# Keys and queries side by side in one tile of three places, in a row-tiled attention

### Which function is being tuned?

```python
q, k, v = split(layernorm(x) @ Wq.T + bq), split(ctx @ Wk.T + bk), split(ctx @ Wv.T + bv)
scores = where(mask, lowest, q @ k.T / sqrt(8))          # per sequence and head
x = x + tanh(g_xattn) * (merge(softmax(scores) @ v) @ Wo.T + bo)
n = layernorm(x)
w = normalised(max(softmax(n @ Wg + bg) - 0.125 * sigmoid(n @ Wt + bt), 0))   # 8 experts
x = x + tanh(g_ffn) * sum_e w[e] * (gelu(n @ W1[e] + b1[e]) @ W2[e] + b2[e])
```

### What does the change do?

Keys and queries go into one tile `kq_st` with three places (g % 3) for the two tiles of two places. Each place holds key and query columns of a row side by side. The four split results lie in one tile in the order low K, high Q, high K, low Q, so that two stores of neighbouring parts, besides two stores of the high parts, take the place of six, and four loads that of eight. In SP's turn the mask is loaded a group earlier and before the stacks, the stacks are loaded before the maxima of the first sequence, and the stores of the low parts follow those of the high parts. The first group's low stores are issued by ScalarE, six weight loads are moved behind the first stack loads, the second context load is moved forward, and the idle products of TensorE that run before the first scores are cut and spread. `headsT` and `x_biased` have one place for two. All else that is not shown is renaming of the same operands, and the first weight splits of ScalarE and VectorE stand later in their order.

```diff
-        k_st = sa("k_st", [P, 2, SLABS, GT], F32R)
-        q_st = sa("q_st", [P, 2, SLABS, GT], F32R)
-        kq_high = sa("kq_high", [P, 2, 2, GT], F32R)
-        kq_low = sa("kq_low", [P, 2, 2, GT], F32R)
+        kq_st = sa("kq_st", [P, 3, SLABS, 2, GT], F32R)
+
+        kq_parts = sa("kq_parts", [P, 2, 4, GT], F32R)
...
-        kq_dram = nc.dram_tensor("kq_scratch", (NG, 2, ROWS * 24, SLABS * GT), F32)
+        kq_dram = nc.dram_tensor("kq_scratch", (NG, ROWS * 24, SLABS * 2 * GT), F32)
...
+            sp.dma_start(ctx_sb[:, 1, :, :], ctx_v[1]).then_inc(ctx_in[1], 16)
...
-            def store(n, c, src, g, done):
-
-                sp.dma_start(high_v[g, n, c], src.bitcast(F32)).then_inc(done, 16)
+            def later_weights():
+
+                sp.dma_start(bo_row[:], a["bo"].partition_broadcast(P)).then_inc(wts_in, 16)
+                sp.dma_start(wo_sb[:], a["woT"]).then_inc(wts_in, 16)
+                sp.dma_start(wg_sb[:], a["wg"]).then_inc(wts_in, 16)
+                sp.dma_start(bg_row[:], a["bg"].partition_broadcast(P)).then_inc(wts_in, 16)
+                sp.dma_start(b1_sb[:], a["b1"]).then_inc(wts_in, 16)
+                sp.dma_start(b2_sb[:], a["b2"]).then_inc(wts_in, 16)
+
+            def rows_of(g, c):
+                return kq_dram[g].rearrange("(r c d) (s x) -> c (d s) r x", r=ROWS, c=3, s=SLABS)[c]
...
             def body(it):
                 if (g := group_at(it, -1)) is not None:
-                    u = g % 2
                     misc_wait_read(sp, "max1", g)
-                    wait_count(sp, tr_low_full, 2 * (g - 2) + 2)
+                    wait_count(sp, tr_low_full, 2 * (g - 3) + 2)
                     for n in range(2):
-                        sp.dma_start(q_st[24 + n::32, u, :, 1 * S:(1 + 1) * S].bitcast(F32), maxT[n * H:(n + 1) * H, 1, :].bitcast(F32)).then_inc(max_in[1][u], 16)
-                if (g := group_at(it, 1)) is not None:
-                    u = g % 2
-                    misc_wait_read(sp, "kq", g)
-                    for n, c in ((0, 1), (1, 2)):
-                        store(n, c, kq_low[:, u, n, :], g, low_stored[u])
+                        sp.dma_start(kq_st[24 + n::32, g % 3, :, 1, 1 * S:(1 + 1) * S].bitcast(F32), maxT[n * H:(n + 1) * H, 1, :].bitcast(F32)).then_inc(max_in[1][g % 3], 16)
                 if (g := group_at(it, 6)) is not None:
                     if g >= 4:
                         if g >= 8:
...
                         sp.dma_start(x_all[:, g * GB:(g + 1) * GB, :], x_v[g]).then_inc(x_group_in[g % 4], 16)
                 if (g := group_at(it, 4)) is not None:
                     u = g % 2
-                    if g > 0:
-                        if g >= 2:
-                            misc_wait_full(sp, "inputs", g - 2)
+                    if g >= 2:
+                        misc_wait_full(sp, "inputs", g - 2)
                         sp.dma_start(ctx_sb[:, u, :, :], ctx_v[g]).then_inc(ctx_in[u], 16)
                 if (g := group_at(it, 2)) is not None:
                     u = g % 2
                     if g > 0:
                         wait_count(sp, wsplit_done, g - 1)
                         sp.dma_start(w_raw[:, u, :], a["w_ffn"][g]).then_inc(w_in[u], 16)
-                if (g := group_at(it, 0)) is not None:
-                    u = g % 2
-                    misc_wait_read(sp, "max0", g)
-                    wait_count(sp, tr_low_full, 2 * (g - 2) + 1)
-                    for n in range(2):
-                        sp.dma_start(q_st[24 + n::32, u, :, 0 * S:(0 + 1) * S].bitcast(F32), maxT[n * H:(n + 1) * H, 0, :].bitcast(F32)).then_inc(max_in[0][u], 16)
-                if (g := group_at(it, 1)) is not None:
-                    u = g % 2
-                    if g == 0:
-                        sp.wait_ge(pad_done, 1)
-                    sp.wait_ge(high_stored[u], g // 2 * 64 + 64)
-                    sp.wait_ge(low_stored[u], g // 2 * 32 + 32)
-                    wait_count(sp, tr_low_full, 2 * (g - 2) + 2)
-                    for r in range(ROWS):
-                        sp.dma_start(k_st[32 * r:32 * r + 24, u, :, :].rearrange("p s t -> p (s t)").bitcast(F32),
-                                     kq_dram[g, 0, 24 * r:24 * r + 24, :]).then_inc(km_in[u], 16)
-                    if g == 0:
-                        sp.wait_ge(pad_done, 1)
-                    sp.wait_ge(high_stored[u], g // 2 * 64 + 64)
-                    sp.wait_ge(low_stored[u], g // 2 * 32 + 32)
-                    wait_count(sp, tr_low_full, 2 * (g - 2) + 2)
-                    for r in range(ROWS):
-                        sp.dma_start(q_st[32 * r:32 * r + 24, u, :, :].rearrange("p s t -> p (s t)").bitcast(F32),
-                                     kq_dram[g, 1, 24 * r:24 * r + 24, :]).then_inc(qm_in[u], 16)
                     if g > 0:
                         wait_count(sp, mask_done, g - 1)
                         sp.dma_start(mask_words[:, u, :, :], mask_v[g]).then_inc(mask_in[u], 16)
+                if (g := group_at(it, 1)) is not None:
+                    u = g % 2
+                    if g == 0:
+                        sp.wait_ge(pad_done, 1)
+                    sp.wait_ge(high_stored[u], g // 2 * 32 + 32)
+                    sp.wait_ge(low_stored[u], g // 2 * 32 + 32)
+                    wait_count(sp, tr_low_full, 2 * (g - 3) + 2)
+                    for r in range(ROWS):
+                        sp.dma_start(kq_st[32 * r:32 * r + 24, g % 3, :, :, :].rearrange("p s n t -> p (s n t)").bitcast(F32),
+                                     kq_dram[g, 24 * r:24 * r + 24, :]).then_inc(kq_in[g % 3], 16)
+                    if g == 0:
+                        later_weights()
+                if (g := group_at(it, 0)) is not None:
+                    misc_wait_read(sp, "max0", g)
+                    wait_count(sp, tr_low_full, 2 * (g - 3) + 1)
+                    for n in range(2):
+                        sp.dma_start(kq_st[24 + n::32, g % 3, :, 1, 0 * S:(0 + 1) * S].bitcast(F32), maxT[n * H:(n + 1) * H, 0, :].bitcast(F32)).then_inc(max_in[0][g % 3], 16)
                 if (g := group_at(it, 2)) is not None:
                     u = g % 2
                     sp.wait_ge(kq_high_done, g + 1)
-                    for n, c in ((0, 0), (0, 2), (1, 0), (1, 1)):
-                        store(n, c, kq_high[:, u, n, :], g, high_stored[u])
+                    for n in range(2):
+                        sp.dma_start(rows_of(g, 0)[:, :, n * GT:(n + 1) * GT], kq_parts[:, u, 2 - n, :].bitcast(F32)).then_inc(high_stored[u], 16)
+                    if g > 0:
+                        misc_wait_read(sp, "kq", g)
+                        for c in (1, 2):
+                            sp.dma_start(rows_of(g, c), kq_parts[:, u, 2 * c - 2:2 * c, :].rearrange("p n t -> p (n t)").bitcast(F32)).then_inc(low_stored[u], 16)
...
+            def first_low_stores():
+
+                rows = kq_dram[0].rearrange("(r c d) (s x) -> c (d s) r x", r=ROWS, c=3, s=SLABS)
+                misc_wait_read(act, "kq", 0)
+                nc.scalar.dma_start(rows[1], kq_parts[:, 0, 0:2, :].rearrange("p n t -> p (n t)").bitcast(F32)).then_inc(low_stored[0], 16)
+                nc.scalar.dma_start(rows[2], kq_parts[:, 0, 2:4, :].rearrange("p n t -> p (n t)").bitcast(F32)).then_inc(low_stored[0], 16)
+
...
-                    wait_count(act, high_stored[u], g // 2 * 64)
+                    wait_count(act, high_stored[u], g // 2 * 32)
+                    wait_count(act, low_stored[u], g // 2 * 32)
                     for n in range(2):
-                        ins = nc.scalar.activation(kq_high[:, u, n, :], misc[:, bank_of("kq"), n * GT:(n + 1) * GT], ACT.Identity,
+                        ins = nc.scalar.activation(kq_parts[:, u, 2 - n, :], misc[:, bank_of("kq"), n * GT:(n + 1) * GT], ACT.Identity,
                                                    bias=bkq[:, n:n + 1])
                     ins.then_inc(kq_high_done, 1)
+                    if g == 0:
+                        first_weights()
+                        first_low_stores()
                 if (g := group_at(it, 0)) is not None:
...
-                nc.vector.memset(k_st[:].bitcast(F32), 1.0).then_inc(pad_done, 1)
+                nc.vector.memset(kq_st[:].bitcast(F32), 1.0).then_inc(pad_done, 1)
...
-                        ins = nc.vector.scalar_tensor_tensor(kq_low[:, u, n, :], misc[:, bank_of("kq"), n * GT:(n + 1) * GT], bkq[:, n:n + 1],
-                                                             kq_high[:, u, n, :].bitcast(F32), ALU.add, ALU.subtract)
+                        ins = nc.vector.scalar_tensor_tensor(kq_parts[:, u, 3 * n, :], misc[:, bank_of("kq"), n * GT:(n + 1) * GT], bkq[:, n:n + 1],
+                                                             kq_parts[:, u, 2 - n, :].bitcast(F32), ALU.add, ALU.subtract)
                     ins.then_inc(misc_read[bank_of("kq")], 1)
+                    if g == 0:
+                        first_weights()
...
```

(76 more changed lines are left out.)

3 lines of the change are left out of this document (removed).

### What does the profiler show before the change?

The page is one execution under the profiler, slowest core; times in us unless marked ns, Lnnn a source line. Parts: engine busy times, 40 slices in busy tenths (PEclk is TensorE's granted clock), DMA queues, the critical chain, the costliest instruction groups (busy, mean ns, idle before and its releaser), DMA issues.

```text
span 674.9 us, 13858 instructions
## 1 busy us (share of the span) xinstructions
PE 613.6 (91%) x4480; PEld 464.6 (69%) x4480; DVE 496.8 (74%) x926; ACT 377.8 (56%) x620; POOL 175.8 (26%) x223
## 2 busy tenths in 40 slices
PE   5798889889888988749999999999999999999998
PEld 4655556556566655437878878878788788787886
DVE  4447787685766676555888888888888888888886
ACT  2134444454544444517766766767667666676673
POOL 5423333333434223210121221221212212212121
PEclk8769898897988899959999999999999999999999
DMA  5545454454543432004112111111112121111110
GB/s 155 180 132 146 130 150 135 131 152 119 159 122 115 124 120 63 3 1 70 48 48 63 48 47 63 48 47 62 47 48 60 47 62 47 47 62 47 46 63 16
DMA packets 50879, 55.14 MB, mean 82 GB/s; under 512 B 10768, under 2 KB 37264, under 8 KB 50832
## 3 DMA queue, kind: packets, MB, share of 16 engines
q1 hardware_dynamic: 50672, 54.51, 27.9%
q10 hardware_dynamic: 160, 0.00, 0.0%
HBM read 39.16 MB, written 14.81 MB: 80 GB/s over the span
## 4 chain that ended last, share of the span: by engine, by line
PE 73%; SPq 10%; DMA 7%; issue 3%; ACT 3%; DVE 2%; POOL 1%; DVEq 0%; ACTq 0%
PE ps_h L1086 9%; PE ps_y L1066 9%; PE ps_y L1067 9%; PE ps_y L1068 9%; PE ps_h L1088 9%; PE ps_h L1087 9%; DMA mask_words<-in_mask 5%; PE scores L872 4%; SPq L401 3%; PE misc L935 3%; SPq L393 3%; SPq L384 2%; PE scores L890 2%; PE misc L863 2%; PE misc L961 2%
## 5 line engine op out<-in xcount | busy, mean ns | idle before, releaser
L618 ACT ACTIVATE h_sb<-ps_h,b_sb 128x512 f32<-128x512 f32 x256 | 176.3, 690 | 109.0 <-PE ps_h L1088 95.6
L823 DVE TENSOR_TENSOR h_low<-h_sb,h_high 128x512 fp32r<-128x512 f32 x256 | 164.3, 682 | 0.0
L819 DVE CAST h_high<-h_sb 128x512 fp32r<-128x512 f32 x128 | 98.5, 770 | 68.5 <-ACT h_sb L618 68.5
L506 POOL TENSOR_TENSOR yT<-yT,weighted 128x512 f32<-128x512 f32 x54 | 69.7, 1291 | 301.8 <-DVE weighted L811 301.8
L648 DVE TENSOR_REDUCE neg_max<-scores 128x8 f32<-128x1024 f32 x64 | 77.8, 1221 | 50.6 <-PE scores L872 50.5
L1086 PE MATMUL ps_h<-x_high,w_high 128*128 (+1 forms) x256 | 102.9, 402 | 2.3 <-ACT h_sb L618 1.6
L1066 PE MATMUL ps_y<-h_high,w_high 128*128 128x512 f32 x256 | 101.6, 397 | 0.8 <-DVE h_low L823 0.8
L1067 PE MATMUL ps_y<-h_low,w_high 128*128 128x512 f32 x256 | 101.4, 396 | 0.0
L1068 PE MATMUL ps_y<-h_high,w_low 128*128 128x512 f32 x256 | 101.1, 395 | 0.0
L1088 PE MATMUL ps_h<-x_high,w_low 128*128 (+1 forms) x256 | 100.0, 391 | 0.0
L1087 PE MATMUL ps_h<-x_low,w_high 128*128 (+1 forms) x256 | 99.9, 390 | 0.0
(11 more groups left out here) (124 smaller groups left out, 783.0 us busy)
## 6 DMA issues: line engine op xcount, KB each, us to landing
w_row<-w_scratch SPq DMA_DIRECT2D x64, 256.0 KB, 3.1
kq_scratch<-kq_high SPq DMA_DIRECT2D x64, 128.0 KB, 2.6
k_st<-kq_scratch SPq DMA_DIRECT2D x64, 96.0 KB
q_st<-kq_scratch SPq DMA_DIRECT2D x64, 96.0 KB
w_raw<-in_w_ffn SPq DMA_DIRECT2D x16, 256.0 KB, 2.9
kq_scratch<-kq_low SPq DMA_DIRECT2D x32, 128.0 KB, 2.1
ctx_sb<-in_ctx SPq DMA_DIRECT2D x16, 128.0 KB, 2.4
out_y<-y_out SPq DMA_DIRECT2D x7, 256.0 KB, 2.3
```

Of the source, the lines that this page charges most:

```text
L618: nc.scalar.activation(h_sb[:, j % HBUF, :], ps_h[:, j % 4, :], ACT.Gelu_apprx_tanh, bias=b1_sb[:, j:j + 1]).then_inc(h_done, 1)
L819: V.tensor_copy(h_high[:, j % HBUF, :], h_sb[:, j % HBUF, :]).then_inc(high_odd, 1)
L823: V.tensor_tensor(h_low[:, j % HBUF, :], h_sb[:, j % HBUF, :], h_high[:, j % HBUF, :].bitcast(F32), ALU.subtract).then_inc(low2_done, 1)
```

### What were the times without the change?

| what | value |
|---|---|
| time, median of 3 runs (lowest, highest) | 675.66 us (673.3, 677.96) |
| profiled execution: its time, its span | 676.67 us, 674.9 us |
| busy share of the span: TensorE, VectorE, ScalarE, GpSimd | 91%, 74%, 56%, 26% |
| TensorE busy, 100 to 140 us, and granted clock | 34.80 of 40 us, 0.91 |
| TensorE busy, 400 to 675 us, and granted clock | 270.56 of 275 us, 1.00 |
| DMA share, 100 to 140 us and 400 to 675 us | 0.48, 0.16 |
| chain that ended last: PE, SP's queue, DMA | 73%, 10%, 7% |
| longest wait of GpSimd, 60 to 270 us: mask transfer | 82.3 us in 13 |

### Faster or slower?

Change in run time: -4.7%.

The changed kernel took 644.5 us (median of four, 641.12 to 645.95) against 675.09 us (673.3 to 677.96) before: a ratio of 0.9534, with a 95% interval of 0.949 to 0.9577. The profiled execution spans 639.3 us and is the fastest of the four, so the two spans differ by 35.6 us where the medians differ by 30.6. Two further executions took 643.21 and 653.24 us; an execution over 1.5% above its kernel's fastest, as the last is, counts as slow and stands outside every ratio here.

A forecast was written before the change was run, and what follows sets the result against it. TensorE was taken to set the pace during attention, stopping once a turn for a transfer, and to bound the untouched second phase. 675.7 us minus 29 for 13 turns minus 3 at the start gave 643.7, predicted as 644 us, range 634 to 658.

The forecast's parts named there:

- The stop for the mask: Each turn, TensorE idles 1.24 us before the next scores, awaiting the mask, issued last on SP's queue, and its cast.
- The turn: The 13 turns from 57.79 to 266.28 us shrink from 16.04 to 13.8 us each, gaining 29 us.
- The start: Before the first scores: earlier ScalarE stores and fewer idle products gain 5 us, less 2 for a larger fill: 3 us.
- So both transfers leave the path.: In each turn, mask issued a turn early and stacks sent before old ones are read no longer delay TensorE: minus 1.24 us.
- The six fewer transfers and the third place: Per turn, six of fourteen key and query transfers go; three places let stacks go out early; no separate size given.
- The way to end slower: Maxima behind 768 KB of stacks arrive 3 us late each turn: turn 16.8 us, kernel 684; slower by over 1%: 0.03.

### Why was the prediction right?

The forecast was 644 us for a measured 644.5.

- **The stop for the mask.** I said that TensorE stands still once a turn, because the mask, which the next scores need, is issued last on SP's queue, and that this sets the pace. This is the main cause. Moving that one issue ahead, in an otherwise unchanged kernel, took it from 677.18 to 652.4 us, 24.8 us; the whole change brings 30.6. What I did not see is what made the mask late: SP waited 50.2 us in 13 turns for the maxima of the first sequence before it issued the stacks (the loads of keys and queries) and, behind them, the mask. In two of the 13 turns the stop was the stacks' own, 3.0 us together; in the other eleven it was the mask's, 16.6 us.
- **The turn.** I took one turn, subtracted a stop and allowed 0.2 us for waits that stay: 13.8 us for 16.04, 29 us in 13 turns. Measured: 13.81 us, and 29.0. (The stop I took off, 1.24 us, stands ahead of that turn; its own, at its end, is 1.26.) The gain is half idle time (26.6 us before, 11.9 after) and half clock (TensorE busy 181.91 us for 167.59, granted clock 0.93 for 1.00). The turn read ran at a granted clock of 1.00, so the price taken from it had both in it; the stop of 1.24 us times 13 would have given 16. That the turn came out within 0.01 us is luck: the turn read holds 13.22 us of busy time and 0.4 besides its stop, the changed one 12.89 and 0.92.
- **The start.** I put it at 3 us, 5 from earlier stores and fewer idle products less 2 for VectorE's larger fill of the tile. Measured: 2.7 us at the first scores. The stacks were issued only 0.73 us earlier; what had held the first scores was 18 idle products in front of them, without a wait, and those were cut (not tried alone). The fill took 5.18 us for 1.76, and the first split of low parts behind it began 2.1 us later (13.74 for 11.63). I did not count the two turns after it, 25.76 us for 29.43. In the profiled executions the sum of gains is therefore 35.6; the medians, 5 us closer, hide this miss.
- **"So both transfers leave the path."** This held for the mask and the stacks, but the maxima came onto it: TensorE waits for them 5.2 us in the 13 turns, where it had not before. I credited the gain to three things together, and they do not work alike. Either the early mask or the early stacks end the stop for the mask: with the mask put back behind the early stacks the kernel stayed at 644.33 us. The new order is worth 10 to 12 us: with the maxima issued ahead of the stacks again it took 656.22 us.
- **The six fewer transfers and the third place.** I counted them as relief. With the old order they give nothing over the early mask alone (656.22 for 652.4 us). Their part is to make the new order bearable: with two of the three places used it took 691.49 us, with fourteen transfers of whole rows 672.1 to 687.93 us in four runs, and with fourteen in which keys and queries were loaded apart, in pieces, 684.09 us.
- **The way to end slower.** I named maxima stuck behind 768 KB of stacks, 3 us late in each turn, at 684 us (my own terms, 13 turns of 16.8 us, give 683). The changed kernel stands close to that edge: its transposed scores wait for the maxima, 5.2 us in 7 turns between 60 and 236 us, 0.56 us in one of them and 1.34 at most. Where each load and low store was cut in two, the maxima went out 2.05 us after they were ready in one turn; in the changed kernel it was 0.03 to 0.8 us over the 13 turns. TensorE waited 2.82 us there, 15.9 us in 13 turns, and the kernel took 672.1 to 687.93 us. That this lies around the 684 I had named is luck: I had reckoned 39 us of waiting and no clock, and two thirds of what those turns lost was clock.

In the kernel with the loads and low stores cut in two, after a wait of 1.29 us the granted clock from 137 to 144 us was 0.51, which is the lower of its two levels, and in the changed kernel, after waits of 0.56 and 1.34 us, it stayed at 1.00. In the kernel before, the slow products of 1.12 us stood behind a stop of 1.66 us and the fast ones of 0.67 us behind one of 1.24 us. The Trainium skill, in "Advanced Engine Details and Errata", section "Clock Domains", says that the PE array's clock is gated to 1.2 GHz when it is idle. The trace agrees that the lower level follows idle time, and shows that it does not follow every wait.

### What carries over to other kernels?

Price a stop from a whole turn without it, not from the stop's length: here the slower clock behind it cost as much again. Before making transfers fewer, look at what is issued last of those that an engine needs next, and at what the queue waits for ahead of it, and move that one ahead of the wait; it brought four fifths of this gain. When something small and urgent is put behind something large in one queue, fewer issues and a free place to load into are what kept it here from being late, and lateness was paid for twice, in waiting and in clock.

### What did the runs show of the hardware?

- **What stands ahead of a transfer counts more than its own size.** In the changed kernel the 8 KB of maxima landed 4.5 to 4.9 us after their issue, behind 768 KB of stacks issued in 1.6 to 3.3 us; with the loads cut in two, issued in 3.2 to 4.4 us, it was 3.3 to 6.5 us; and where the issues of the same stacks were spread over 6.4 us or more, 1.7 to 2.4 us. The mask's 32 KB landed 3.1 us after issue (median) ahead of the stacks and 6.1 us behind them. The Trainium skill, in "DMA: Bandwidth & Descriptors", section "Queues, rings and completion order", says that each DMA engine takes the descriptors of a ring in order. These lags agree with that; no run here shows a single ring.
- **Issuing is not small.** A load of whole rows took 0.36 us of SP's queue, 192 or 96 KB alike; one of four pieces a row 0.757. Now and then an issue took far longer: 2.06 us is the longest load in the changed kernel, with a median of 0.364. The Trainium skill, in the same page's section "Issuing engines are not separate DMA queues", calls the sequencer's time to start a DMA usually small relative to the DMA. Here eight loads of whole rows took 3.2 us to issue and 6.7 us from first issue to last landing, and eight of pieces took 6.4 us to issue; the measurement decides. What stretches single issues was not tried.
- **The same wait can cost its length or several times that.** In the kernel with the loads cut in two, a wait of 1.29 us was followed by seven microseconds at a granted clock of 0.51, and one of 2.82 us by seven at 0.50. With the maxima issued first again, a wait of 0.94 us ahead of the scores at 201.60 was followed by a mean of 0.67 from 202.3 to 207.5 us. In the changed kernel the longest wait for the maxima was 1.3 us, and the clock stayed at 1.00 over the 13 turns. So the length of the wait alone does not tell it, and what else counts was not tried.
